# Scatters counted one tile behind, a gate's tangent moved into the tile loop, the last sums split over two engines

## The edit

GpSimd counts a scatter's landing one tile behind the last one issued, not two. ScalarE writes Relu/2 to r_d and then multiplies r_d by the gate's tangent in place; only then may the tile be scattered. The last sums are plain additions of y_in to X. Batches 0 and 1 are added by GpSimd once it has counted all landings, batches 2 to 7 by VectorE, and SyncE stores in the order 2, 3, 4, 0, 5, 6, 1, 7.

```diff
--- before.py
+++ after.py
@@ -299,7 +299,7 @@
         of_ok, gi_ok, si_ok = sem("of_ok"), sem("gi_ok"), sem("si_ok")
         rows_ok, y_out, y_ok = ([sem(f"rows_ok{j}") for j in range(3)], [sem(f"y_out{j}") for j in range(3)],
                                 [sem(f"y_ok{j}") for j in range(KT)])
-        y_seq, real_ok = sem("y_seq"), sem("real_ok")
+        y_seq, real_ok, relu_ok, y0p_ok, x4p_ok = sem("y_seq"), sem("real_ok"), sem("relu_ok"), sem("y0p_ok"), sem("x4p_ok")
         tr_mm, gh_ok, glo_ok, y0_ok = sem("tr_mm"), sem("gh_ok"), sem("glo_ok"), sem("y0_ok")
         weh_ok, wel_ok, gate_mm, gt_ok, gt_mm, sel_ok, rank_ok = (sem("weh_ok"), sem("wel_ok"), sem("gate_mm"), sem("gt_ok"), sem("gt_mm"),
                                                            sem("sel_ok"), sem("rank_ok"))
@@ -425,8 +425,11 @@
                 for b in range(2 * q, 2 * q + 2):
                     for k in range(TOP):
                         sp.dma_start(y_in[:, b, k, :], yv[:, b, k, :]).then_inc(y_ok[q], 16)
-            for b in range(B):
-                sp.wait_ge(x4_ok, CREDIT + b + 1)
+            for b in (2, 3, 4, 0, 5, 6, 1, 7):
+                if b < 2:
+                    sp.wait_ge(x4p_ok, CREDIT + b + 1)
+                else:
+                    sp.wait_ge(x4_ok, CREDIT + b - 1)
                 sp.dma_start(out[b], X[:, b, :]).then_inc(out_done, 16)
             for j in range(3):
                 sp.wait_ge(y_out[j], 16 * ((NT - j + 2) // 3))
@@ -435,7 +438,7 @@
 
         @block.gpsimd
         def _(gp):
-            start_counts(gp, (ones_ok, y_seq, eps_ok, rstd_ok, wkl_ok, wvl_ok, wql_ok, wo_lo_ok, rope_ok, wbl_ok, x2_ok, kz_ok,
+            start_counts(gp, (ones_ok, y_seq, y0p_ok, x4p_ok, eps_ok, rstd_ok, wkl_ok, wvl_ok, wql_ok, wo_lo_ok, rope_ok, wbl_ok, x2_ok, kz_ok,
                               va_ok, kb_ok, wel_ok))
             nc.gpsimd.memset(ln_eps[:, :], LN_EPS)
             nc.gpsimd.memset(minus_half[:, :], -0.5).then_inc(ones_ok, 1)
@@ -600,10 +603,14 @@
                 if 3 * KT + 3 * i + 2 < EX * KT:
                     expert_lo(*divmod(3 * KT + 3 * i + 2, KT))
                 put_rows(i)
-                if i >= 2:
-                    landed(i - 2)
-            landed(NT - 2)
+                if i >= 1:
+                    landed(i - 1)
             landed(NT - 1)
+            gp.wait_ge(y_ok[0], 64)
+            for b in range(2):
+                nc.gpsimd.tensor_tensor(X[:, b, :], y_in[:, b, 0, :], X[:, b, :], ALU.add).then_inc(y0p_ok, 1)
+                gp.wait_ge(y0p_ok, CREDIT + b + 1)
+                nc.gpsimd.tensor_tensor(X[:, b, :], y_in[:, b, 1, :], X[:, b, :], ALU.add).then_inc(x4p_ok, 1)
 
 
         @block.scalar
@@ -622,7 +629,7 @@
             for dst, src in small:
                 ac.dma_start(dst, src).then_inc(consts_in, 16)
             start_counts(ac, (ot_ev, prep_a, gates_ok, hth_ok, cth_ok, wkh_ok, wvh_ok, wqh_ok, wo_hi_ok, v_ok, th_ok, ex_ok, ah_ok, wbh_ok,
-                              lge_ok, zt_ok, pq_ev, p_ok, pt_ok, gelu_ok, weh_ok, r_ok, gt_ok, gh_ok))
+                              lge_ok, zt_ok, pq_ev, p_ok, pt_ok, gelu_ok, weh_ok, relu_ok, r_ok, gt_ok, gh_ok))
 
             def hi_part(dst, raw, done):
                 nc.scalar.activation(dst, raw, ACT.Copy).then_inc(done, 1)
@@ -835,7 +842,9 @@
                 ac.wait_ge(td_ok, CREDIT + i + 1)
                 if i >= 3:
                     ac.wait_ge(y_out[i % 3], 16 * (i // 3))
-                nc.scalar.activation(r_d[:, i % 3, :], ps[:, 4 + i % 4, :], ACT.Relu, scale=1.0 / TOP).then_inc(r_ok, 1)
+                nc.scalar.activation(r_d[:, i % 3, :], ps[:, 4 + i % 4, :], ACT.Relu, scale=1.0 / TOP).then_inc(relu_ok, 1)
+                ac.wait_ge(relu_ok, CREDIT + i + 1)
+                nc.scalar.activation(r_d[:, i % 3, :], r_d[:, i % 3, :], ACT.Copy, scale=tanh_g[:, 3:4]).then_inc(r_ok, 1)
 
             rows_hi(0)
             for i in range(NT):
@@ -1285,11 +1294,11 @@
                 biased(i)
                 for n in range(3 * KT + 3 * i, min(3 * KT + 3 * i + 2, EX * KT)):
                     expert_lo(n)
-            for b in range(B):
+            for b in range(2, B):
                 ve.wait_ge(y_ok[b // 2], 64)
-                nc.vector.scalar_tensor_tensor(X[:, b, :], y_in[:, b, 0, :], tanh_g[:, 3:4], X[:, b, :], ALU.mult, ALU.add).then_inc(y0_ok, 1)
-                ve.wait_ge(y0_ok, CREDIT + b + 1)
-                nc.vector.scalar_tensor_tensor(X[:, b, :], y_in[:, b, 1, :], tanh_g[:, 3:4], X[:, b, :], ALU.mult, ALU.add).then_inc(x4_ok, 1)
+                nc.vector.tensor_tensor(X[:, b, :], y_in[:, b, 0, :], X[:, b, :], ALU.add).then_inc(y0_ok, 1)
+                ve.wait_ge(y0_ok, CREDIT + b - 1)
+                nc.vector.tensor_tensor(X[:, b, :], y_in[:, b, 1, :], X[:, b, :], ALU.add).then_inc(x4_ok, 1)
 
 
         @block.tensor
```

## The program it belongs to

```python
def _L1_ffn_ref(x, W_gate, b_gate, W_e, b_e):
    logits = x @ W_gate + b_gate
    _, top_idx = jax.lax.top_k(logits, TOP_K)          # TOP_K = 2
    y_all = jax.nn.relu(jnp.einsum('bsd,edh->bseh', x, W_e) + b_e)
    y = jnp.take_along_axis(y_all, top_idx[..., None], axis=2)
    return y.mean(axis=2)
...
x = x + jnp.tanh(g_xattn[1]) * _L1_xattn_ref(_layernorm(x, axis=-1), ...)
x = x + jnp.tanh(g_ffn[1]) * _L1_ffn_ref(_layernorm(x, axis=-1), ...)
return x
```

## The kernel as it stood

| what | value |
|---|---|
| median of 3 runs | 1075.96 us |
| the profiled execution: time, span | 1074.52 us, 1072.7 us |
| share of the span busy: PE, DVE, ACT, POOL | 90%, 58%, 31%, 38% |
| from the first y_rows scatter to the last (23 of them) | 966.93 to 1052.34 us |
| y_in reads: first issue, last issue, median to landing | 1052.14, 1060.0 us, 5.7 us |
| sums of VectorE: first start, last start | 1058.49, 1069.43 us |
| out_x stores: first issue, last issue | 1060.5, 1070.2 us |

### Its profile

How to read it: one execution, slowest core, us unless ns; L and a number is a source line. 1 busy time by engine, 2 the same in 40 slices (tenths; PEclk the granted TensorE clock), 3 DMA queues, 4 the chain that set the end, 5 groups by cost and what they waited for, 6 DMA issues and landing times.

```text
span 1072.7 us, 14283 instructions
## 1 busy us (share of the span) xinstructions
PE 962.3 (90%) x4851; PEld 739.6 (69%) x4851; DVE 622.4 (58%) x1078; ACT 337.5 (31%) x599; POOL 411.1 (38%) x404
## 2 busy tenths in 40 slices
PE   4899999999998999999999988969999998848891
PEld 4677778877777877778777666727677675346671
DVE  5775664465753565752756655655456554958435
ACT  4322142142241142242231321125555457322220
POOL 4551532431531421620623334355443332617541
PEclk9899999999998999999999998989999997559996
DMA  8020110020100110200200203060000002223347
GB/s 289 11 79 1 48 61 10 4 76 29 50 30 12 40 40 30 79 1 11 75 5 1 70 1 98 1 244 11 11 20 10 0 0 96 79 108 117 129 137 264
DMA packets 37591, 63.77 MB, mean 59 GB/s; under 512 B 5600, under 2 KB 13216, under 8 KB 37408
## 3 DMA queue, kind: packets, MB, share of 16 engines
q1 hardware_dynamic: 32416, 50.70, 13.9%
q0 software_dynamic: 3680, 12.06, 3.4%
q10 hardware_dynamic: 1440, 0.24, 0.1%
HBM read 52.77 MB, written 10.22 MB: 59 GB/s over the span
## 4 chain that ended last, share of the span: by engine, by line
PE 78%; DVE 7%; issue 6%; POOL 5%; DMA 2%; ACT 2%; SPq 0%; ACTq 0%; DVEq 0%; POOLq 0%
PE ps L1303 16%; PE ps L1304 15%; PE ps L1305 15%; PE ps L1515 5%; PE ps L1392 5%; PE ps L1534 5%; PE ps L1400 4%; PE ps L1522 3%; PE ps L1408 2%; PE ps L1502 2%; POOL y_rows L589 2%; POOL rows_in L580 1%; PE ps L1584 1%; DVE at_lo L981 1%; PE ps L1313 1%
## 5 line engine op out<-in xcount | busy, mean ns | idle before, releaser
L481 POOL TENSOR_TENSOR q_t<-rot_a,rot_b 128x512 f32<-128x512 f32 x64 | 82.5, 1288 | 148.5 <-DVE rot_b L906 148.5
L1303 PE MATMUL ps<-wo_hi,at_hi 128*128 128x512 f32 x256 | 108.8, 425 | 18.5 <-DVE at_lo L981 11.8
L904 DVE TENSOR_TENSOR rot_a<-ps,cos 128x512 f32<-128x512 f32 x80 | 55.3, 691 | 115.5 <-PE ps L1305 115.5
L548 POOL TENSOR_TENSOR k_blk<-k_raw,m_full 32x512 f32<-32x512 f32 x64 | 80.8, 1262 | 89.7 <-ACT k_raw L764 85.9
L1303 PE MATMUL ps<-xt_hi,wq_hi 128*128 128x512 f32 x256 | 108.3, 423 | 0.2 <-issue 0.2
L1305 PE MATMUL ps<-xt_hi,wq_lo 128*128 128x512 f32 x256 | 101.7, 397 | 0.0
L1304 PE MATMUL ps<-xt_lo,wq_hi 128*128 128x512 f32 x256 | 101.7, 397 | 0.0
L1305 PE MATMUL ps<-wo_hi,at_lo 128*128 128x512 f32 x256 | 100.3, 392 | 0.0
L1304 PE MATMUL ps<-wo_lo,at_hi 128*128 128x512 f32 x256 | 100.1, 391 | 0.0
L709 ACT ACTIVATE at_hi<-ps 128x512 fp32r<-128x512 f32 x64 | 38.2, 597 | 189.4 <-PE ps L1408 189.4
L986 DVE TENSOR_TENSOR X<-ps,X 128x512 f32<-128x512 f32 x64 | 44.3, 692 | 84.8 <-PE ps L1305 84.8
(11 more groups left out here) (220 smaller groups left out, 2221.1 us busy)
## 6 DMA issues: line engine op xcount, KB each, us to landing
wq_raw<-in_wq SPq DMA_DIRECT2D x8, 1024.0 KB, 5.5
wo_raw<-in_wo SPq DMA_DIRECT2D x8, 1024.0 KB, 5.3
w_raw<-in_we SPq DMA_DIRECT2D x8, 1024.0 KB, 9.4
y_in<-y_rows SPq DMA_DIRECT2D x16, 256.0 KB, 5.7
X<-in_x SPq DMA_DIRECT2D x4, 512.0 KB, 13.3
wk_raw<-in_wk SPq DMA_DIRECT2D x8, 256.0 KB, 3.0
q_t<-in_ctx_t SPq DMA_DIRECT2D x2, 1024.0 KB, 10.6
wv_raw<-in_wv SPq DMA_DIRECT2D x4, 512.0 KB, 4.6
```

The source lines that it names most:

```text
L481: nc.gpsimd.tensor_tensor(dst, rot_a[:, r % 2, :], rot_b[:, r % 2, :], ALU.add).then_inc(rope_ok, 1)
L548: last = nc.gpsimd.tensor_tensor(k_blk[part, j, grp, :, hd, :], heads(k_raw[part, grp, :]), heads(m_full[part, j, :]), ALU.mult)
L904: nc.vector.tensor_tensor(heads(rot_a[:, r % 2, :]), heads(bank), bcast(cos[:, :], 4), ALU.mult)
L1303: nc.tensor.matmul(dst, w_hi, x_hi, start=start and k == 0, stop=False)
```

## Expected

Bounds: the three-tile chain in the tile loop, then the last sums. Reads about 0.3 us later and sums ending near 1074.1 instead of 1070.2 give +3.9 us, less half a microsecond: 1079.4 us, 8 in 10 within 1075.5 to 1082.0.

## Measured

The kernel now needs 0.58% more time.

| | median | runs | ratio to before | 95% interval |
|---|---|---|---|---|
| before | 1076.54 us | 6 (1075.0 to 1080.34) | | |
| changed | 1083.47 us | 6 (1081.67 to 1084.6) | 1.0058 | 1.0039 to 1.0078 |

The kernel before was run three more times beside the changed one, so its median here is that of six. The change made the kernel slower by 0.58%, 6.9 us between the medians; the ratio is estimated from all executions and need not be the quotient of two medians. The profiled execution took 1081.9 us with a span of 1080.1 us, 7.4 us more than the span before. TensorE's mean granted clock is 0.948 in both.

What follows compares the result with a forecast made beforehand.

Steps and rivals of the forecast that it cites:

- the longer chain: Tile loop: ScalarE's second pass adds about 0.63 us a turn over five turns, last scatters about 3.2 us later.
- the earlier count: End of tile loop: counting landings one tile behind lets the reads of y_in start 2.9 us earlier.
- from the eighth tile only: Tile loop: the pass's delay was counted from the eighth tile on, as five turns, about 3.2 us.
- The price of one turn: Tile loop: one more activation of 0.60 us and its semaphore, about 0.63 us a turn of 10.88 us.
- begin with the second quarter of y_in: Last sums: VectorE begins with batch 2, whose data land about 2 us after the first quarter, near 1060.7.
- the two engines take turns: Last sums: GpSimd's four additions add 4 x 1.3 to 1.5 us to VectorE's 7.9 us; end near 1074.1.
- The half microsecond taken off: Last sums: half a microsecond deducted from +3.9 us, since some additions may fall into gaps.
- The strongest way to the other side: Additions overlap freely, chain hides behind matmuls, reads start 2.5 us earlier, transfers set the end, about 1073 us; faster: 0.15.

## Review

### Why the kernel became slower, and where the prediction missed

I forecast 1079.4 us within 1075.5 to 1082.0; the kernel took 1083.47. The direction was right and the size half of what it was: 3.4 us forecast, 6.9 measured.

The main cause is ScalarE's second pass over each tile. It stands on a chain that closes over three tiles, since GpSimd issues gather i+4 only behind scatter i: scatter, gather, transposes, matmuls, bias, Relu, pass, scatter. Put into the kernel before (with the plain additions at the end that go with it), the pass made it 0.37% slower (0.18% to 0.56%), 3.9 us, and moved the first read of y_in from 98.07 to 103.17 us behind the first gather. Taken out of the changed kernel, the tangent then missing from the result, it gave back 5.4 us, and that read came 4.96 us earlier. With the pass kept and the gather put ahead of the scatter, TensorE waited for no rows behind the first tile and the changed kernel fell from 1083.47 to 1073.16 us, under the kernel before. So the chain is what the loop's time hangs on, and the pass lengthens it. What the pass costs off this chain wasn't measured, since the kernel before wasn't run with the gather ahead; the tiles then followed one another by 3.36 us, set by bias, Relu, pass and the split into high and low parts, where tiles that wait for no rows take 3.23 us without the pass.

The second cause is the division of the last sums between VectorE and GpSimd. With all eight batches on VectorE the changed kernel took 1077.81 us, 5.7 us less, and from the first read to the end it needed 21.40 us instead of 24.31. The execution times don't tell which cause is larger; the traces give the pass 5.0 to 5.1 us and the division 2.9 to 3.5. Counting landings one tile behind goes the other way, by itself 0.13% faster (0.02% to 0.24%). Added up, that is -0.13%, +0.37% for the pass and +0.39% for the division (1.0026 for the changed kernel without the pass, less 0.9987 for the count alone), 0.63% in all, and 0.58% was measured. Each of these has an interval of 0.1% to 0.2% either way, so the sum only says that nothing large is missing.

Step by step:

- The prediction let the longer chain and the earlier count nearly cancel, so that the reads start 0.3 us later. This step failed: they start 2.8 us later, counted from the first gather. The count was sized well: 2.9 us forecast, 3.03 measured alone. The pass was sized too small: 3.2 us forecast, 5.0 to 5.1 measured. I let it count from the eighth tile only, and there it cost 3.2 us (taken out of the changed kernel) to 3.7 us (put into the kernel before). The other 1.4 to 1.8 us lie ahead of the eighth scatter, where I had counted nothing. In the changed kernel that scatter came 46.62 us behind the first gather instead of 44.98: 0.9 us of this stand already before the first scatter, 0.6 between scatters 5 and 6, where TensorE waits for a weight's low part.
- The price of one turn, 0.63 us, was too small as well. A turn took 11.87 us instead of 10.88. Of the 0.99 us, 0.71 lie between the transposes and the scatter, where the pass is, and 0.28 between the gather's issue and the transposes; but this second stretch also varied from 3.87 to 4.29 us within the kernel before. I took the pass for another activation of 0.60 us, but it takes 0.73.
- The pass's 0.73 us agree with the Trainium skill, "ScalarE: Activation LUTs", section "What ACT_TABLE_LOAD costs", which gives an activation 186 ns plus 0.833 ns an element and about 93 ns more for each operand that is a pointer to one value a partition. An estimate from these figures for 512 elements is 613 ns with the Relu's constant scale, where the trace has 599, and 706 ns with the tangent as scale, where the trace has 725.
- The prediction let VectorE begin with the second quarter of y_in, about 8.3 us behind the first read. Right in kind, too small: it began 9.63 us behind it, with the sums undivided 7.22 us. The second quarter took longer than the 2 us behind the first that I had allowed: 3.3 to 4.1 us in the four kernels whose VectorE was seen waiting for both.
- The prediction let the two engines take turns, so that the sums take 13.4 us. They took 12.1 us. VectorE's sums took 1.63 to 1.74 us beside GpSimd's and 0.69 us without, so each of the four cost about 1 us and not 1.3 to 1.5. VectorE's twelve took 12.1 us, and with GpSimd's moved behind them 9.1 us, 1.0 of it a wait. All sixteen on VectorE took 11.4 us. So the four that were given away saved VectorE nothing.
- That the two slow each other down agrees with the Trainium skill, "SBUF — State Buffer", section "Who interferes with whom": an instruction of VectorE with two inputs in SBUF contends with one of GpSimd that reads SBUF. Here such an addition takes 1.63 to 1.74 us instead of 0.69.
- The late begin, 1.4 us more than forecast, and the sums, 1.3 us less, cancel by luck. The forecast has the sums end 21.7 us behind the first read, and that is where they ended. The half microsecond taken off for additions that fall into gaps was not found: all four of GpSimd's had one of VectorE's beside them. Of the 4.0 us by which the span's growth of 7.4 us exceeds the 3.4 forecast, 2.5 are the late reads, 0.5 this deduction, and 0.8 lie ahead of the first gather, where the change does nothing.
- The strongest way to the other side, sums that overlap freely and a chain hidden behind the matmuls, didn't come about in either half.

The pass's length could have been read from the trace before, in rows with the same kinds of operands (groups of instructions: line, operation, shapes, count, busy us, mean ns, idle before):

```profile
L769 ACT ACTIVATE p_t<-ps 128x512 f32<-128x512 f32 x64 | 38.2, 597 | 77.6 <-PE ps L1522 77.6
L628 ACT ACTIVATE w_hi<-w_raw 128x512 fp32r<-128x512 f32 x32 | 18.0, 614 | 0.0
L652 ACT ACTIVATE v_ones<-ps,tanh_g 128x512 f32<-128x512 f32 x16 | 11.0, 688 | 32.9 <-PE ps L1305 32.9
```

All three are copies. With a gate's tangent as scale one takes 688 ns instead of 597, and with SBUF instead of PSUM as the source 614. Both hold for the pass, so an estimate from these rows is 688 + 614 - 597 = 705 ns, where it took 725.

What stays open is the exact price of the division of the sums: 2.9 us by the traces with the pass, 3.5 us by those without it, 3.2 to 5.7 us between medians. Moving GpSimd's share to the last two batches didn't help (24.22 us from the first read to the end, with batches 0 and 1 24.31), since its additions then stood behind the last data.

### What to carry to other kernels

Before work is added to an engine that is busy a third of the time, follow the buffers round once: when one engine's program issues the next load behind a store that waits for this work, the added time can be paid once a turn, however idle the engine is. Here moving that load ahead of the store took off 10.3 us, and taking the work out 5.4. Count such a chain from the first tile on, and take the duration of the new instruction from one with the same kinds of operands. Giving a part of a chain of short sums to a second engine gained nothing here, because each slowed the other and VectorE had to begin with data that land later.

### What the runs showed that I had not expected

Executions of these kernels differ already ahead of the changed code: the first gather came between 952.07 and 959.75 us in eight profiled executions, with the same code ahead of it but for the start values of a few semaphores.

In the tile loop, too, one code took two courses. The changed kernel and the one with GpSimd's sums moved to the end have the same loop. At tile 6 TensorE waited 2.97 us for a weight's low part in one and 1.10 us in the other. The timelines of TensorE (start, duration, engine, line, operation, [idle before <-releaser]), first the changed kernel:

```profile
989.33 0.79 PE L1312 MATMUL ps<-w_hi,gx_hi 128*128 x1 [2.97 <-DVE w_lo L1165]
...
990.77 0.63 PE L1312 MATMUL ps<-w_hi,gx_hi 128*128 x1
```

then the one with the sums moved:

```profile
986.26 0.49 PE L1312 MATMUL ps<-w_hi,gx_hi 128*128 x1 [1.10 <-DVE w_lo L1165]
986.59 0.40 PE L1313 MATMUL ps<-w_lo,gx_hi 128*128 x1
```

And the windows of 985 to 1000 us (window, its length, busy us and instructions of PE, PEld, DVE, ACT and POOL, granted clock, DMA share, GB/s), in the same order:

```profile
985.00:1000.00 15.00, 10.29 (x44) 7.87 (x44) 8.68 (x12) 3.74 (x7) 7.51 (x7) 0.89 0.32 100
```

```profile
985.00:1000.00 15.00, 12.16 (x58) 9.55 (x57) 8.29 (x11) 6.59 (x11) 8.43 (x8) 1.00 0.38 124
```

After the longer wait the matmuls take 0.63 us instead of 0.40 for some 3 us, and the granted clock of the stretch is 0.89 instead of 1.00. That is a part of it at 1.2 GHz instead of all at 2.4. From scatter 5 to scatter 6 it took 7.47 us with the fall and 4.20 us without. Of the eight profiled executions here seven had the longer wait (2.85 to 3.16 us) and one the short one, whose kernel has the changed kernel's loop. So two single traces can differ by as much as one of this change's parts; the traces from which the pass and the division are priced above all had the longer wait.
